# Longer warming products, a finer split of the narrow linear weights, and one narrow store

## The diff under test

Four things. The products of the idle tile have 512 columns instead of 128, and there are fewer of them (14 instead of 56 at the start, 3 for 10, 3 and 2 for 12 and 6 between the hops). The piece of six narrow blocks becomes one of four and one of two; `LATE` rises from 2 to 3, so that ScalarE squares both of them and the last. The narrow sums of the two row tiles lie in two neighbouring banks of PSUM, `pair`, and one VectorE instruction adds both to the residual. One DMA stores both. The banks of the wide sums and the narrow sums change places.

```diff
-WL_PARTS = [(0, 4, 0), (4, 4, 0), (8, 4, 0), (12, 4, 0), (0, 8, 1), (8, 6, 1), (14, 2, 1)]
+WL_PARTS = [(0, 4, 0), (4, 4, 0), (8, 4, 0), (12, 4, 0), (0, 8, 1), (8, 4, 1), (12, 2, 1), (14, 2, 1)]
...
-FAST_STORES = 4
+FAST_STORES = 3
...
-        idle = sb("idle", [P, P], BF16)
+        idle = sb("idle", [P, 512], BF16)
...
-        LATE = 2
+        LATE = 3
...
-        bank = [st.enter_context(nc.psum_tensor(f"f_bank{i}", [P, 512], F32)) for i in range(8)]
+        pair = st.enter_context(nc.psum_tensor("f_pair", [P, 2, 512], F32))
+        bank = [pair[:, i - 1, :] if i in (1, 2) else st.enter_context(nc.psum_tensor(f"f_bank{i}", [P, 512], F32)) for i in range(8)]
...
-        y_ps = [bank[i][:, 0:c1 - c0] for i, (_, c0, c1) in zip((1, 2, 7, 0), Y_PARTS)]
+        y_ps = [bank[i][:, 0:c1 - c0] for i, (_, c0, c1) in zip((7, 0, 1, 2), Y_PARTS)]
...
-            for i, (t, c0, c1) in enumerate(Y_PARTS):
-                sp.wait_ge(out_ready, i + 1)
+            for t in range(OT):
+                c0, c1 = COLUMNS[0]
+                sp.wait_ge(out_ready, t + 1)
                 sp.dma_start(T["out"][t * P:(t + 1) * P, c0:c1], out_t[:, t, c0:c1]).then_inc(stored, 16)
+            c0, c1 = COLUMNS[1]
+            sp.wait_ge(out_ready, OT + 1)
+            sp.dma_start(T["out"].rearrange("(t p) d -> p t d", p=P)[:, :, c0:c1], out_t[:, :, c0:c1]).then_inc(stored, 16)
...
-                    pe.matmul(free_bank[:, 0:P], idle[:, :], idle[:, :], start=True, stop=True)
+                    pe.matmul(free_bank[:, :], idle[:, 0:P], idle[:, :], start=True, stop=True)
...
-            WARM_BETWEEN = [0, 12, 6, 0]
+            WARM_BETWEEN = [0, 3, 2, 0]
...
-            keep_warm(56, bank[2])
+            keep_warm(14, bank[2])
...
-            keep_warm(10, bank[2])
+            keep_warm(3, bank[2])
...
-            add_rows(2)
-            add_rows(3)
+            c0, c1 = COLUMNS[1]
+            dve.wait_ge(y_ready, 2 * OT)
+            V.tensor_tensor(out_t[:, :, c0:c1], pair[:, :, 0:c1 - c0], x1[:, :, c0:c1], ALU.add).then_inc(out_ready, 1)
```

## What the kernel has to compute

```python
x = x + _L0_xattn_ref(ctx_512, _layernorm(x, axis=-1), W0, a_self0, a_neigh0, b0, W1, a_self1, a_neigh1, b1)
x = x + _L0_ffn_ref(_layernorm(x, axis=-1), w_gating, w_linear)

# gat_layer (twice per sequence)
e = jax.nn.leaky_relu(attn_self[:, :, None] + attn_neigh[:, None, :], 0.2)
e = e + -1e10 * (1.0 - adj)[None, :, :]
alpha = jax.nn.softmax(e, axis=-1)
out = elu(jnp.einsum('hnm,hmo->hno', alpha, feat) + b)

# feed-forward layer, _qdot rounds both operands to float8_e4m3fn
gate_value = gelu(_qdot(x, w_gating[0]))          # 512 -> 2048
activations = gate_value * _qdot(x, w_gating[1])  # 512 -> 2048
outputs = _qdot(activations, w_linear)            # 2048 -> 512
```

## The kernel as it stood

| | before |
|---|---|
| device time, median of 3 runs | 57.29 us (57.24 to 58.68) |
| device time of the profiled execution | 56.51 us |
| span of the profiled execution, slowest core | 55.1 us (53.6 to 55.1 over the cores) |
| TensorE busy | 47.8 us, 87% of the span |
| VectorE busy | 37.9 us, 69% |
| ScalarE busy | 32.8 us, 60% |
| GpSimd busy | 11.5 us, 21% |
| share of the span of the linear weights' DMA in the chain that ended last | 34% |

### Profiler output for the unedited kernel

The page is one execution under the profiler, slowest core; times in us unless marked ns, Lnnn a source line. Parts: engine busy times, 40 slices in busy tenths (PEclk is TensorE's granted clock), DMA queues, the critical chain, the costliest instruction groups (busy, mean ns, idle before and its releaser), DMA issues.

```text
span 55.1 us, 1131 instructions; the slowest of 8 cores (53.6 to 55.1 us)
## 1 busy us (share of the span) xinstructions
PE 47.8 (87%) x410; PEld 37.9 (69%) x410; DVE 37.9 (69%) x101; ACT 32.8 (60%) x65; POOL 11.5 (21%) x30
## 2 busy tenths in 40 slices
PE   2999998999999995999883999999999999379450
PEld 2999875958584682985563998898888765056430
DVE  0701989359029639919964488999999999879740
ACT  0901853040269876520790499999999999940450
POOL 4300019995000000040024997000000000000000
DMA  0399999999999999998999999999999999992803
GB/s 0 76 351 167 221 333 307 333 170 76 88 94 88 68 83 94 88 88 62 91 88 86 94 92 92 92 74 82 81 90 84 90 79 72 81 91 15 284 4 95
DMA packets 3319, 6.40 MB, mean 116 GB/s; under 512 B 497, under 2 KB 1777, under 8 KB 3186
## 3 DMA queue, kind: packets, MB, share of 16 engines
q0 software_dynamic: 2160, 3.15, 71.5%
q1 hardware_dynamic: 1152, 3.18, 19.7%
q10 hardware_dynamic: 2, 0.00, 0.1%
HBM read 15.24 MB, written 0.52 MB: 286 GB/s over the span
## 4 chain that ended last, share of the span: by engine, by line
DMA 42%; PE 25%; DVE 15%; POOL 7%; ACT 5%; issue 2%; DVEq 0%; ACTq 0%
DMA f_w_linear<-wl 34%; DMA s_x_t<-x 8%; PE f_bank L322 7%; POOL f_w_linear L242 4%; PE f_bank L314 3%; PE f_bank L307 3%; PE f_bank L281 3%; PE f_bank L266 3%; ACT f_square L470 3%; DVE f_top L507 2%; DVE f_x_less L546 2%; DVE f_x L549 2%; DVE f_bn L554 2%; DVE f_xq L563 2%; POOL f_rms L253 2%
## 5 line engine op out<-in xcount | busy, mean ns | idle before, releaser
L350 PE MATMUL f_bank<-f_x_T,f_w_gating 128*128 128x256 fp8e4 (+1 forms) x160 | 14.4, 251 | 0.0
L350 PEld LDWEIGHTS f_bank<-f_x_T,f_w_gating 128*128 128x128 fp8e4 x160 | 13.0, 98 | 1.3
L380 PE MATMUL f_bank<-f_w_linear,f_acts 128*128 128x384 fp8e4 (+1 forms) x64 | 7.5, 273 | 2.0 <-DMA f_w_linear<-wl 2.0
L261 PE MATMUL f_bank<-f_idle 128*128 128x128 bf16 x84 | 7.7, 271 | 1.0 <-DVE f_idle L499 1.0
L380 PEld LDWEIGHTS f_bank<-f_w_linear,f_acts 128*128 128x128 fp8e4 x64 | 4.8, 98 | 4.6 <-DMA f_w_linear<-wl 2.8
L261 PEld LDWEIGHTS f_bank<-f_idle 128*128 128x128 bf16 x84 | 7.2, 127 | 1.0 <-DVE f_idle L499 1.0
L322 PE MATMUL f_bank<-s_W,f_h_T 128*128 128x256 f32 x32 | 7.7, 390 | 0.0
L322 PEld LDWEIGHTS f_bank<-s_W,f_h_T 128*128 128x128 f32 x32 | 5.6, 189 | 1.6 <-DVE f_h_T L539 0.5
L242 POOL DMA_DIRECT2D f_w_gating<-wg x8 | 4.4, 589 | 6.2 <-DMA s_x_t<-x 6.2
L496 DVE SCALAR_TENSOR_TENSOR f_seen<-f_w_gating,f_seen 128x512 uint32<-128x512 uint32 x8 | 5.5, 684 | 0.0
L460 ACT ACTIVATE f_gelu<-f_gate 128x512 bf16<-128x512 bf16 x8 | 5.0, 631 | 0.3
(11 more groups left out here) (94 smaller groups left out, 61.3 us busy)
## 6 DMA issues: line engine op xcount, KB each, us to landing
f_w_gating<-wg POOLq DMA_DIRECT2D x8, 256.0 KB, 17.6
s_x_t<-x SPq DMA_DIRECT2D x2, 512.0 KB, 5.6
s_W<-W SPq DMA_DIRECT2D x1, 1024.0 KB, 9.9
f_w_linear<-wl POOLq DMA_DIRECT2D x4, 192.0 KB, 15.2
s_first<-first SPq DMA_DIRECT2D x1, 546.0 KB, 8.3
out<-f_e SPq DMA_DIRECT2D x2, 192.0 KB, 2.3
f_w_linear<-wl POOLq DMA_DIRECT2D x1, 128.0 KB, 17.2
out<-f_e SPq DMA_DIRECT2D x2, 64.0 KB, 1.7
```

Source lines behind the costliest of these rows:

```text
L261: pe.matmul(free_bank[:, 0:P], idle[:, :], idle[:, :], start=True, stop=True)
L350: mm = pe.matmul(dst[j % 2][:, i * OWN + r0:i * OWN + r1], w[:, g, k, i * P:(i + 1) * P], x_T[:, k, r0:r1], start=(k == 0), stop=(k == KD ...
L380: mm = pe.matmul(y_ps[c * OT + t], acts8[:, k, t * P:(t + 1) * P], w8_linear[c][:, k, :], start=(k == 0), stop=(k == HB - 1))
```

## A guess before measuring

The linear weights' stream and the work behind its last pieces were taken to bound the end; flag gaining 0.2 to 0.3 us, last store 0.5 to 0.7, 0.4 us came off 57.29: 56.9 us, between 56.4 and 57.5.

## Measured

New time over old: 1.014, so slower.

The kernel became slower: 57.38 us against 56.94 us (medians of 20 runs each), and the ratio, over the executions in which no half of the chip ran slower than the other, is 1.014, with an interval of 1.010 to 1.017. The profiled execution of after has a span of 55.8 us on its slowest core, 53.9 to 55.8 over the cores, where before had 53.6 to 55.1. Over the eight cores the mean span rose by 0.33 us, from 54.52 to 54.85 us.

A forecast was written before the change was run, and what follows sets the result against it.

The forecast's parts named there:

- The longer warming products were to end about where the old ones did: Start of TensorE's work: nearly the same columns; 0.1 us they may add comes long before the weights land.
- One store instead of two: End of the kernel: one store issue fewer, estimated to take 0.2 us off the end.
- Four of the six blocks were to land earlier: Tail: behind the last landing ScalarE squares at most twice (-0.4 us), TensorE does 8 narrow products instead of 16 (0.53 us less).
- 0.2 to 0.3 us were forecast for the flag and more for the stores: End of the program: the flag gains 0.2 to 0.3 us, the last store 0.5 to 0.7 us.
- 128 more packets: Weight stream: 8 more packets per DMA engine, fixed part some 0.025 us each, +0.2 us.
- The feared other side: Weight stream: small packets cost as much as mean ones, last landing 1.3 us later, about 58.3 us; no separate chance.
- The end of the program was taken as either the flag or the last store: End of the program: whichever of the two ends it, 0.4 us was taken off 57.29 us.
- The time from issue to landing, 1.7 us: Tail: two stores of 64 KB follow the additions, each some 1.7 us under way.

## Review

### Why the prediction was wrong

Some 0.4 us less were forecast, and the kernel took 0.44 us more, 57.38 us against 56.94 us. The main cause of the measured 1.4% is an instruction fetch that the longer warming products moved. The kernel after has 62 warming products fewer on TensorE, 22 instead of 84, each of them two instructions. Instructions come by DMA in this trace, in packets of 16,384 bytes, and the third of these in the span started between 48.7 and 49.5 us before and between 51.1 and 52.8 us after. It holds one of the core's 16 DMA engines for 0.9 to 1.5 us. At its new place it meets the stores of the output: on the slowest core one DMA engine was held until 54.04 us, wrote its last 8 rows of a wide store and then its 16 rows of the narrow one, one after the other, until 55.29 us, while the others were done by 54.55 us. SyncE's last wait grew from 0.3 to 1.4 us. In the mean of the cores the time behind the last addition grew by 0.58 us, from 1.96 to 2.54 us, and the last addition ended 0.25 us earlier: together the 0.33 us by which the mean span grew. What shows the cause: 40 products of one column added at 44 us, which bring the fetch back to 50.1 to 51.4 us and are 1.14 us more work for TensorE, take the kernel from 1.013 or 1.014 to 0.996 (0.991 to 1.001) of before. And over the 64 cores of eight profiled executions the time behind the last addition was 1.92 to 2.15 us wherever this fetch had ended before that addition, and 2.05 to 5.40 us wherever it ended later.

Point by point:

- The longer warming products were to end about where the old ones did, and what they add was to come long before the weights land, so that it costs nothing. Their own end is right (6.74 us against 6.63). The conclusion, that they cannot reach the end of the kernel, is the step that failed. The long warming products alone, in the kernel before, made it 2.9% slower (1.020 to 1.038); put back to the old ones in the kernel after, they left it at 0.995 (0.989 to 1.001). The prediction counted their time, and not their number of instructions.
- One store instead of two was to take 0.2 us off the end. Mis-sized, though not the cause. With one addition and one store as the only change, the time from the end of the addition to the end of the span was 1.94 us, and before 1.96: it gains nothing. With the fetch in its way the single store is the better form: the kernel after with its narrow sums stored by two transfers was at 1.026, and after itself at 1.013 on the same chip. So the change's own single store hid about half of what its warming products cost.
- Four of the six blocks were to land earlier, and ScalarE and TensorE to have less behind the last landing. Right in kind, smaller in size. Over the cores the last addition ended 0.25 us earlier than before (mean 52.31 us against 52.56), and the flag's last operation began 0.15 us earlier (52.57 against 52.73), where 0.2 to 0.3 us were forecast for the flag and more for the stores.
- 128 more packets were to cost 0.2 us. The weight queue had 144 packets more, and its share of the engines' time was 70.2% of a longer span against 71.5%; the last weight packet ended at 50.75 us in the mean of the cores against 50.74 before. No cost is seen. The feared other side, 1.3 us by these packets, was the wrong rival: the kernel was slower, but not through them.
- The end of the program was taken as either the flag or the last store, each moved by what computes ahead of it. The time from issue to landing, 1.7 us, was treated as a constant. It was 2.7 us on the slowest core, and 1.9 us on core 1, where the fetch was over at 52.4 us, before the narrow rows were written.

Two things about the fetch are in the Trainium skill. "Runtime: NRT & Kernel Launch", section "Instruction fetch mechanics", says that the instructions are refilled in blocks of 16 KiB, 256 instructions, by a DMA queue that the sequencer drives. The packets of 16,384 bytes agree; and 124 instructions fewer are then about half a block, an estimate from that figure. The trace has the third fetch nearer to the end of TensorE's program, though not by that much: before, 57 to 87 of its 820 matmuls and weight loads were still to start then, and after at most 17 of 700. The section also says that crossing a boundary costs "one DMA tail-bump, mostly hidden". Here it is hidden at 49 us and not at 52 us, where it cost 0.6 us of end gap in the mean of the cores. "DMA: Bandwidth & Descriptors", section "Queues, rings and completion order", says that a DMA engine goes round between its queues by whole packets; the eight wide rows that start at 54.02 us, as a packet of 1.52 us ends, agree.

What stays open: that the queue of the 16 KB packets is TensorE's follows from what moves it. Taking 124 of TensorE's instructions away moved it, adding 80 moved it back, and joining the addition and the store alone left it at 49.4 to 51.3 us. It is not written on the packets. The kernel with the 40 added products was timed on another chip than the kernel without them; each is held against before on its own chip. Why the two narrow stores suffer more than the single one was not isolated. One part is seen: with the long warming products alone SyncE took 0.97 to 1.52 us to issue the second store, against 0.43 us before, and was through 0.3 to 0.4 us after the fetch ended; the issue of the single store took 0.39 us. On core 1 of the kernel with the long warming products alone, the narrow rows of one DMA engine started at 56.15 us, after three further instruction packets of 8 KB that ran between 54.78 and 56.30 us, so that one delay seems to have led into the next.

### What to carry to other kernels

Here the instructions saved on TensorE moved all three fetches behind them, the first from between 13 and 15 us to between 22 and 25 us, and each fetch held one DMA engine of the core for about a microsecond. In another kernel, look where the fetch packets fall before and after, above all beside the last store, which here waited for its slowest DMA engine. When the work ends earlier and the program ends later, read the last wait of SyncE and the single packets behind the burst. Then move the fetch by a few small instructions whose results are not used, at a place where the engine waits anyway, to see what it costs.

### What was not expected of the hardware

The third fetch packet of 16 KB took 0.9 to 1.5 us on one DMA engine in before and after and up to 1.75 us in the experiments, and others up to 2.3 us in the middle of the kernel, whereas a row of 1,536 bytes took 0.065 us at the stores and one of 512 bytes 0.027 us. Warming products that end at 12 us decided by their number how long the stores at 53 us took: in the kernel before, 1.96 us from the last addition to the end of the span with 84 of them, and 4.03 us with 22.
